# A graph-network block: the batches in another order, some with three groups, and b2 added by a matmul

## The chip, the cores and the metric

One core of a Trainium2 chip runs the whole program. The metric is device time in microseconds (us), from one launch, the median of several runs.

## The reference

6250 nodes with 256 features, 106250 edges with 96 features, sorted by their destination node. Cut to what is computed:

```python
h0   = relu(layernorm(x))                              # 6250 x 256
out1 = segment_sum(edge, dst)                          # 6250 x 96
out2 = segment_max(edge, dst)                          # 0 where a node has no edge
out3 = out1 / max(count, 1)
h    = concat([h0, out1, out2, out3, u[0]], axis=1)    # 256 + 3*96 + 64 columns
h    = relu(h @ W1 + b1) @ W2 + b2                     # hidden layer: 1024
y    = x + (h + h0)
```

All data is float32.

## The kernel before

**Tiles and slots.** Each of the 128 partitions owns 49 consecutive nodes. The kernel counts their edges at the start and sorts each partition's nodes by degree, so that tile 0 holds every partition's node of lowest degree and tile 48 that of highest. Tables `LOW` and `CAP` hold, per tile, the lowest and highest degree expected. A tile's edges come by two indirect DMAs on GpSimd (POOL): the first k1 = LOW edges from the start of the node's run, and k2 = CAP - LOW ending at its end. The two overlap where a node has fewer edges than CAP, so for the sums the second part is multiplied by a 0/1 mask, one ScalarE instruction for each edge slot (`mask`, L388). For the maxima the overlap does no harm.

**Groups and batches.** One or two tiles with the same LOW and CAP form a group; it uses one of two edge buffers (`ell`, `es`), group g the buffer g % 2. `BATCHES` (L44) lists the groups of each batch, one or two; a batch has two to four tiles. The gather of group g + 2 waits until the tree of group g is done (`gather_group`, L311).

**Trees.** VectorE adds and takes maxima by halving: `tree_head` (L716) adds the unmasked slots onto the masked ones, `tree_mid` (L739) does the first halving, `tree_tail` (L746) the rest into `cat`. ScalarE then writes the means (`means`, L421). Each tile of `cat` is transposed by TensorE into the PSUM tile `tps` (`transposes`, L503), of which there is one. ScalarE copies it rounded to `inh` (`in_hi`, L430) and VectorE the remainder to `inl` (`in_lo`, L823); only then may the next tile be transposed.

**Layers.** Layer 1 (L517) and layer 2 (L538) work on 8 chunks of 128 hidden units for each batch, in three passes that split float32 into a high and a low part: high x high, high x low of the weights, low x high. One chunk of layer 1 is 13 matmuls with as many columns as the batch has nodes; one of layer 2 is 6 matmuls of 128x256 for each two tiles. ScalarE applies Relu twice (`relu`, L402: L407 in full into `hf`, L409 rounded into `hh`), VectorE subtracts (`lo`, L816). Relu of chunk C waits for lo of chunk C - 1.

**Order.** There is no planner. Each engine's order is written out by hand as a loop over stages s and chunks m (PE L555, DVE L866, ACT L452, POOL L349). In stage s, TensorE multiplies batch s, and the others prepare batch s + 1: at which m each piece stands in the queues of ScalarE and VectorE is given by the `if m ==` lines. Transposes of a batch's tiles stand behind the chunks m = 2, 3, 5 and 6 (`TRANS_AT`). On VectorE the b2 vector, copied to all 128 partitions at the start (L251), is added to x in `residual` (L832, second loop, L843); `output` (L846) adds the PSUM result and POOL scatters it (`scatter`, L318).

The start-up before stage 0 (SP L233, ACT L367 to L381, PE L491 to L501, DVE L573 to L711) counts the edges, sorts, loads and splits the weights. W2 is loaded into a part of edge buffer 0, so that the third gather waits for w2l (L878).

Of the kernel before, what the change touches and what calls it, by code (L numbers as in the profile page):

```python
# [13 lines left out]
P = 128  # L14


def gnn_block(nc, x, dst, edge, u, W1, b1, W2, b2, out):
# [3 lines left out]
    N, D = x.shape  # L21
# [22 lines left out]
    BATCHES = [[(4, 5)], [(6, 7)], [(8, 9), (44,)], [(10, 11), (45,)], [(12, 13), (46,)], [(14, 15), (47,)], [(16, 17), (48,)],  # L44
               [(18, 19), (42, 43)], [(20, 21), (40, 41)], [(22, 23), (38, 39)], [(24, 25), (36, 37)], [(26, 27), (34, 35)],
               [(28, 29), (32, 33)], [(0, 1), (2, 3)], [(30, 31)]]
# [16 lines left out]
    assert all(len(gs) <= 2 for gs in BATCHES)  # L63
# [44 lines left out]
    b2b = sbuf("b2b", [P, D])  # L108
# [40 lines left out]
    u0, b1c = sbuf("u0", [G, 1]), sbuf("b1c", [P, HC])  # L149
    junkd, junka = ([catf[:, a + 304 * i:a + 304 * (i + 1)] for i in range(2)] for a in (1216, 1824))  # L150
# [33 lines left out]
    thr_ready, act_counts, dve_counts = S("thr_ready"), S("act_counts"), S("dve_counts")  # L184
# [4 lines left out]
    dve_step, dve_turn, mb_step, t1_step = S("dve_step"), S("dve_turn"), S("mb_step"), S("t1_step")  # L189
# [41 lines left out]
    with nc.Block() as block:  # L231

        @block.sync  # L233
        def _(sp):
# [16 lines left out]
            sp.dma_start(b2b[:, :], b2.rearrange("(a d) -> a d", a=1).broadcast_to([P, D])).then_inc(c_in, 16)  # L251
# [115 lines left out]
        def _(act):  # L367
# [13 lines left out]
            act.activation(w2h[:, :, :], raw2.rearrange("p (c d) -> p c d", d=D), ACT.Copy).then_inc(w_hi, 1)  # L381

# [69 lines left out]
            for s in range(-1, NB):  # L452
                b = s + 1
                n, gs, ahead = width(b) if b < NB else 0, groups_in(b), groups_in(b + 1)
                for m in range(HC):
                    if m == 1:
                        for k in range(min(n, 1)):
                            norm(b, k)
                    if m == 2:
                        for k in range(1, min(n, 2)):  # L460
                            norm(b, k)
                        if n:
                            means(gs[0])
                    if m == 3:
                        in_high(b, 0)
                        for k in range(2, n):
                            norm(b, k)
                    if m == 4:
                        in_high(b, 1)
                    if m == 5 and len(gs) > 1:  # L470
                        means(gs[1])
                    if m == 6:
                        in_high(b, 2)
                    if m == 7:
                        in_high(b, 3)
                    if s >= 0:
                        if s * HC + m == 0:
                            act.wait_ge(bias_set, 1)
                        relu(s * HC + m)
                    if m == 0 and len(gs) > 1:  # L480
                        mask(gs[1], 1, 2)
                    if m == 6 and ahead:
                        root(b + 1)
                    if 4 <= m < 7 and ahead:
                        mask(ahead[0], m - 4, 3)
                    if m == 7 and len(ahead) > 1:
                        mask(ahead[1], 0, 2)

        @block.tensor
        def _(pe):  # L490
# [5 lines left out]
            pe.wait_ge(c_in, 64)  # L496
# [41 lines left out]
            def layer2(C):  # L538
                b, m = C // HC, C % HC
                n = width(b)  # L540
                if m == 0:
                    if b >= 2:
                        pe.wait_ge(evac_done, evac_count(b - 2))
                pe.wait_ge(hi_done, C + 1)
                for j in range(n):
                    for wt in (w2h, w2l):
                        pe.matmul(ybank(b, j)[:, j % 2 * D:(j % 2 + 1) * D], hh[C % 3][:, ks(j)], wt[:, m, :],  # L547
                                  start=(m == 0 and j % 2 == 0 and wt is w2h), stop=False, skip_group_check=True)
# [24 lines left out]
        def _(dve):  # L573
# [23 lines left out]
            V.tensor_tensor(out=t1[:, :], in0=lowrow[:, :], in1=caprow[:, :], op=ALU.subtract).then_inc(t1_step, 1)  # L597
            V.tensor_scalar(out=last1[:, :], in0=lowrow[:, :], scalar1=-1.0, scalar2=float(NE), op0=ALU.mult, op1=ALU.add)
            V.memset(badw[:, 1:4, :], 0.0)
            dve.wait_ge(t1_step, 1)  # L600
            V.tensor_scalar(out=last2[:, :], in0=t1[:, :], scalar1=float(NE), scalar2=None, op0=ALU.add)
            dve.wait_ge(seam_in, 16)
# [229 lines left out]
            def residual(b):  # L832
# [6 lines left out]
                last.then_inc(dve_step, 1)  # L839
                dve.wait_ge(dve_step, next(step))  # L840
                for j in range(0, n, 2):
                    w = min(2, n - j)
                    last = V.tensor_tensor(out=xr[:, b % XS, j:j + w, :], in0=xr[:, b % XS, j:j + w, :], in1=b2b[:, None, :].broadcast_to([P, w, D]), op=ALU.add)  # L843
# [22 lines left out]
            for s in range(-1, NB + 1):  # L866
                b = s + 1
                n, gs = (width(b), g_of[b]) if b < NB else (0, [])
                for m in range(HC):
# [6 lines left out]
                    if m == 1 and s < 0:  # L876
                        dve.wait_ge(w_hi, KC // 2 + 2)
                        V.tensor_tensor(out=w2l[:, :, :], in0=raw2.rearrange("p (c d) -> p c d", d=D), in1=w2h[:, :, :], op=ALU.subtract).then_inc(w_lo, 1)  # L878
# [9 lines left out]
                    if m == 4:  # L888
                        in_low(b, 1)
                        if len(gs) > 1:  # L890
                            tree_tail(gs[1])
                    if m == 5:
                        if s + 2 < NB:
# [33 lines left out]
```

## Time and profile before

| | us |
|---|---|
| median of 3 runs | 577.4 (576.6 to 577.92) |
| the profiled execution | 576.6 |
| its span, first to last instruction | 574.4 |
| TensorE matmuls busy | 481.2 (84%) |
| VectorE busy | 470.0 (82%) |
| ScalarE busy | 351.0 (61%) |
| GpSimd busy | 242.0 (42%) |
| mean granted TensorE clock | 0.978 |

The busy shares are means over the whole span, start-up included. PE is TensorE, DVE VectorE, ACT ScalarE, POOL GpSimd, SP SyncE. A row of the trace gives a start and a duration in us, the engine and the line of the program, the tile written and those read, and in brackets the idle time before it with what ended it. The end of a matmul is modelled, and those in a row overlap, so the distance between starts is the better measure of what one costs.

### The profile page before, as it was taken

What the parts mean: (1) busy time and instruction counts of PE and PEld (TensorE: products, weight loads), DVE (VectorE), ACT (ScalarE), POOL (GpSimd) and SP (SyncE); (2) the same over time, 40 slices, a digit from 0 to 9 for tenths busy, and PEclk for the clock granted to TensorE, in tenths of its full rate; (3) what the DMA queues carried; (4) which work ended last, traced back from release to release, by engine and by line L of the source; (5) the groups of instructions that cost most, each with busy time, mean ns of one, the idle gap of its engine ahead of it and who ended that gap; (6) DMA issues with size and microseconds to landing.
All of it is one profiled execution on the core that took longest, in us unless ns stands there. A gap on an engine that the chain in (4) does not pass through costs nothing.

```text
span 574.4 us, 8775 instructions
## 1 busy us (share of the span) xinstructions
PE 481.2 (84%) x3016; PEld 443.3 (77%) x3016; DVE 470.0 (82%) x888; ACT 351.0 (61%) x951; POOL 242.0 (42%) x251
## 2 busy tenths in 40 slices
PE   0020569889999999877999999999999999999991
PEld 0020559889999899867988888888888888888991
DVE  4896768898998999989999998999989889793220
ACT  0934638676768586684856757667577685743330
POOL 2055430716182746645277274571752714202021
PEclk9999979898999999998999999999999999999997
DMA  2935430525253454733446245441550524001010
GB/s 79 287 97 172 139 132 2 171 100 181 100 165 142 152 182 141 246 105 126 157 147 212 70 137 193 151 167 66 184 199 15 158 90 156 34 0 38 1 38 18
DMA packets 18836, 71.12 MB, mean 124 GB/s; under 512 B 4571, under 2 KB 5755, under 8 KB 18776
## 3 DMA queue, kind: packets, MB, share of 16 engines
q0 software_dynamic: 15408, 65.72, 34.1%
q1 hardware_dynamic: 3378, 4.79, 2.8%
q8 instruction: 24, 0.39, 0.3%
q14 instruction: 26, 0.21, 0.1%
HBM read 64.09 MB, written 6.85 MB: 124 GB/s over the span
## 4 chain that ended last, share of the span: by engine, by line
PE 60%; DVE 15%; DMA 8%; ACT 7%; issue 5%; POOL 3%; SPq 0%; DVEq 0%; POOLq 0%; ACTq 0%
PE l1ps L527 24%; PE l1ps L531 12%; PE yps L547 11%; DVE work L736 9%; DMA work<-in_edge_attr,idx 6%; PE yps L551 6%; PE tps L512 3%; PE l1ps L536 3%; ACT work L398 3%; POOL work L308 2%; ACT cat L373 2%; DVE cat L736 1%; POOL out_y L322 1%; DMA work<-in_dst 1%; DVE inl L825 1%
## 5 line engine op out<-in xcount | busy, mean ns | idle before, releaser
L308 POOL DMA_INDIRECT work<-in_edge_attr,idx x98 | 118.4, 1208 | 202.5 <-DVE cat L736 153.3
L527 PE MATMUL l1ps<-inh,w1h 128*128 128x512 f32 (+2 forms) x480 | 173.8, 368 | 2.1 <-ACT hh L409 1.4
L527 PE MATMUL l1ps<-inh,w1l 128*128 128x512 f32 (+2 forms) x480 | 169.3, 359 | 0.0
L736 DVE TENSOR_TENSOR work<-work 128x768 f32<-128x768 f32 (+14 forms) x174 | 151.4, 902 | 1.1
L407 ACT ACTIVATE hf<-l1ps,b1e 128x512 f32<-128x512 f32 (+2 forms) x120 | 72.6, 605 | 108.2 <-PE l1ps L536 108.0
L398 ACT ACTIVATE work<-work,mk 128x96 f32<-128x96 f32 x435 | 122.5, 367 | 26.3 <-DMA work<-in_edge_attr,idx 26.0
L531 PE MATMUL l1ps<-inl,w1h 128*128 128x512 f32 (+2 forms) x480 | 112.9, 358 | 0.0
L821 DVE TENSOR_TENSOR hl<-hf,hh 128x512 fp32r<-128x512 f32 (+2 forms) x120 | 71.3, 594 | 42.8 <-ACT hh L409 37.1
L527 PEld LDWEIGHTS l1ps<-inh,w1h 128*128 128x128 f32 x480 | 92.7, 193 | 10.5 <-issue 2.0
L322 POOL DMA_INDIRECT out_y<-xr,oidx x49 | 68.3, 1393 | 77.1 <-DVE xr L852 63.0
L527 PEld LDWEIGHTS l1ps<-inh,w1l 128*128 128x128 f32 x480 | 93.0, 194 | 7.8
L547 PE MATMUL yps<-w2h,hh 128*128 128x256 f32 x392 | 98.5, 282 | 0.0
L547 PE MATMUL yps<-w2l,hh 128*128 128x256 f32 x392 | 98.1, 281 | 0.0
L531 PEld LDWEIGHTS l1ps<-inl,w1h 128*128 128x128 f32 x480 | 85.6, 193 | 10.3
L547 PEld LDWEIGHTS yps<-w2h,hh 128*128 128x128 f32 x392 | 74.3, 190 | 2.6
L547 PEld LDWEIGHTS yps<-w2l,hh 128*128 128x128 f32 x392 | 74.4, 190 | 2.4
L409 ACT ACTIVATE hh<-l1ps,b1e 128x512 fp32r<-128x512 f32 (+2 forms) x120 | 72.0, 600 | 0.0
L725 DVE TENSOR_TENSOR work<-work 128x1344 f32<-128x1344 f32 (+15 forms) x52 | 71.1, 1367 | 0.9
L551 PE MATMUL yps<-w2h,hl 128*128 128x256 f32 x392 | 66.2, 282 | 2.5 <-DVE hl L821 2.5
L301 POOL DMA_INDIRECT xr<-in_x,nid x49 | 51.3, 1047 | 36.1 <-DVE nid L643 21.5
L512 PE MATMUL tps<-ident,cat 128*128 128x128 f32 x196 | 31.3, 284 | 41.5 <-ACT cat L427 38.4
L512 PEld LDWEIGHTS tps<-ident,cat 128*128 128x128 f32 x196 | 22.7, 145 | 44.9 <-DVEq L786 34.5
(126 smaller groups left out, 478.5 us busy)
## 6 DMA issues: line engine op xcount, KB each, us to landing
work<-in_L_gnn_W SPq DMA_DIRECT2D x3, 1024.0 KB, 7.4
work<-in_edge_attr,idx POOLq DMA_INDIRECT x98, 5.3
xr<-in_x,nid POOLq DMA_INDIRECT x49, 4.0
out_y<-xr,oidx POOLq DMA_INDIRECT x49, 3.1
work<-in_dst SPq DMA_DIRECT2D x1, 415.0 KB
dstp<-in_dst SPq DMA_DIRECT2D x1, 415.0 KB
work<-in_L_gnn_W SPq DMA_DIRECT2D x3, 128.0 KB, 7.5
xr<-in_L_gnn_W SPq DMA_DIRECT2D x1, 256.0 KB, 11.1
```

The source lines that it names most:

```text
L308: pool.indirect_dma_start(out=ell[g % 2][:, at:at + kk * F], out_offset=None, in_=edge, in_offset=bass.IndirectOffsetOnAxis(ap=idx[:, a + ...
L322: pool.indirect_dma_start(out=out, out_offset=bass.IndirectOffsetOnAxis(ap=oidx[:, i:i + 1], axis=0), in_=xr[:, b % XS, k, :], in_offset=None,
L398: last = act.activation(es[g % 2][:, at * F:(at + 1) * F], ell[g % 2][:, src:src + F], ACT.Copy, scale=mk[:, a + j, e:e + 1])
L407: act.activation(hf[C % 2][:, 0:cols], l1ps[C % 2][:, 0:cols], ACT.Relu, bias=b1e[:, m:m + 1])
L409: act.activation(hh[C % 3][:, 0:cols], l1ps[C % 2][:, 0:cols], ACT.Relu, bias=b1e[:, m:m + 1]).then_inc(hi_done, 1)
L512: pe.transpose(tps[:, ks(c)], cat[:, k, ks(c)], ident[:, :])
L527: pe.matmul(ps, wt[:, c, ks(m)], inh[b % 2][:, c, 0:cols], start=(c == 0 and wt is w1h), stop=False)
L531: pe.matmul(ps, w1h[:, c, ks(m)], inl[b % 2][:, c, 0:cols], start=False, stop=False)
L547: pe.matmul(ybank(b, j)[:, j % 2 * D:(j % 2 + 1) * D], hh[C % 3][:, ks(j)], wt[:, m, :], start=(m == 0 and j % 2 == 0 and wt is w2h), stop ...
L551: last = pe.matmul(ybank(b, j)[:, j % 2 * D:(j % 2 + 1) * D], hl[C % 3][:, ks(j)], w2h[:, m, :], start=False, stop=(m == HC - 1), skip_gro ...
L736: return V.tensor_tensor(out=slots(buf, n, per, 0, size // 2) if out_ is None else out_, in0=slots(buf, n, per, 0, size // 2), in1=slots(b ...
L821: V.tensor_tensor(out=hl[C % 3][:, 0:cols], in0=hf[C % 2][:, 0:cols], in1=hh[C % 3][:, 0:cols], op=ALU.subtract).then_inc(lo_done, 1)
```

## The change

1. `BATCHES` gets another order and another pairing: 14 batches instead of 15. Two of them, (10,11),(45),(48) and (12,13),(46),(47), have three groups. The queues of ScalarE and VectorE get places for a third group.
2. b2 is no longer added by VectorE. A row of ones times a row of b2 (high part in partition 0, low part in partition 32, zeros between) is the first matmul into each output bank, ahead of layer 2's first chunk. What this needs is set up in the start-up.

```diff
-    BATCHES = [[(4, 5)], [(6, 7)], [(8, 9), (44,)], [(10, 11), (45,)], [(12, 13), (46,)], [(14, 15), (47,)], [(16, 17), (48,)],
-               [(18, 19), (42, 43)], [(20, 21), (40, 41)], [(22, 23), (38, 39)], [(24, 25), (36, 37)], [(26, 27), (34, 35)],
-               [(28, 29), (32, 33)], [(0, 1), (2, 3)], [(30, 31)]]
+    BATCHES = [[(4, 5)], [(6, 7)], [(8, 9), (44,)], [(28, 29), (30, 31)], [(26, 27), (32, 33)], [(0, 1), (2, 3)],
+               [(24, 25), (34, 35)], [(10, 11), (45,), (48,)], [(22, 23), (36, 37)], [(12, 13), (46,), (47,)], [(20, 21), (38, 39)],
+               [(18, 19), (40, 41)], [(16, 17), (42, 43)], [(14, 15)]]
...
-    b2b = sbuf("b2b", [P, D])
+    b2x, onesb = sbuf("b2x", [33, 2 * D], f32r), sbuf("onesb", [33, P], f32r)
...
 SyncE
-            sp.dma_start(b2b[:, :], b2.rearrange("(a d) -> a d", a=1).broadcast_to([P, D])).then_inc(c_in, 16)
+            for i in range(2):
+                sp.dma_start(b2s[:, i * D:(i + 1) * D], b2.rearrange("(a d) -> a d", a=1).broadcast_to([33, D])).then_inc(c_in, 16)
...
 ScalarE, start-up, behind w2h
+            act.wait_ge(c_in, 80)
+            act.wait_ge(b2_clear, 1)
+            for r in (0, 32):
+                last = act.activation(b2x[r:r + 1, :], b2s[r:r + 1, :], ACT.Copy)
+            last.then_inc(w_hi, 1)
...
 ScalarE, stages
                     if m == 6:
+                        if len(gs) > 2:
+                            means(gs[2])
                         in_high(b, 2)
...
+                    if m in (3, 4) and len(gs) > 2:
+                        mask(gs[2], m - 3, 2)
                     if m == 6 and ahead:
                         root(b + 1)
-                    if 4 <= m < 7 and ahead:
-                        mask(ahead[0], m - 4, 3)
+                    first = 4 if len(gs) < 3 else 5
+                    if first <= m < 7 and ahead:
+                        mask(ahead[0], m - first, 7 - first)
...
 TensorE
-            pe.wait_ge(c_in, 64)
+            pe.wait_ge(c_in, 80)
...
                 if m == 0:
                     if b >= 2:
                         pe.wait_ge(evac_done, evac_count(b - 2))
+                    for j in range(0, n, 2):
+                        w = min(2, n - j) * D
+                        pe.matmul(ybank(b, j)[:, 0:w], onesb[:, :], b2x[:, 0:w], start=True, stop=False, skip_group_check=True)
                 pe.wait_ge(hi_done, C + 1)
                 for j in range(n):
                     for wt in (w2h, w2l):
                         pe.matmul(ybank(b, j)[:, j % 2 * D:(j % 2 + 1) * D], hh[C % 3][:, ks(j)], wt[:, m, :],
-                                  start=(m == 0 and j % 2 == 0 and wt is w2h), stop=False, skip_group_check=True)
+                                  start=False, stop=False, skip_group_check=True)
...
 VectorE, start-up
+            V.memset(b2x[:, :].bitcast(f32), 0.0).then_inc(b2_clear, 1)
+            V.memset(onesb[:, :].bitcast(f32), 0.0).then_inc(dve_step, 1)
+            dve.wait_ge(dve_step, next(step))
             V.tensor_scalar(out=last2[:, :], in0=t1[:, :], scalar1=float(NE), scalar2=None, op0=ALU.add)
+            for r in (0, 32):
+                V.memset(onesb[r:r + 1, :].bitcast(f32), 1.0)
...
 VectorE, residual
-                last.then_inc(dve_step, 1)
-                dve.wait_ge(dve_step, next(step))
-                for j in range(0, n, 2):
-                    w = min(2, n - j)
-                    last = V.tensor_tensor(out=xr[:, b % XS, j:j + w, :], in0=xr[:, b % XS, j:j + w, :], in1=b2b[:, None, :].broadcast_to([P, w, D]), op=ALU.add)
                 last.then_inc(xb_done, 1)
...
 VectorE, stages
                     if m == 1 and s < 0:
-                        dve.wait_ge(w_hi, KC // 2 + 2)
+                        dve.wait_ge(w_hi, KC // 2 + 3)
+                        V.tensor_tensor(out=b2x[32:33, :], in0=b2s[32:33, :], in1=b2x[32:33, :], op=ALU.subtract)
...
                         if len(gs) > 1:
                             tree_tail(gs[1])
+                        if len(gs) > 2:
+                            tree_head(gs[2])
                     if m == 5:
+                        if len(gs) > 2:
+                            tree_mid(gs[2])
+                            tree_tail(gs[2])
                         if s + 2 < NB:
                             moments(s + 2)
```

## Rows read from the trace of the kernel before

**Rows 1.** The page, part 1: busy us, share of the span, instructions.

```profile
PE 481.2 (84%) x3016; PEld 443.3 (77%) x3016; DVE 470.0 (82%) x888; ACT 351.0 (61%) x951; POOL 242.0 (42%) x251
```

**Rows 2.** The chain that ended last: start us, us, what.

```profile
145.89 1.41 PE l1ps L527 x8
149.25 1.41 PE l1ps L527 x8
...
434.12 1.87 PE l1ps L527 x8
438.57 1.87 PE l1ps L527 x8
443.56 1.87 PE l1ps L527 x8
```

**Rows 3.** Timeline of ScalarE: the first Relu of stages 1, 2, 3 and 8.

```profile
94.45 0.48 ACT L407 ACTIVATE hf<-l1ps,b1e 128x256 f32<-128x256 f32 x1
...
121.28 0.56 ACT L407 ACTIVATE hf<-l1ps,b1e 128x384 f32<-128x384 f32 x1
...
151.58 0.58 ACT L407 ACTIVATE hf<-l1ps,b1e 128x384 f32<-128x384 f32 x1 [0.45 <-PE l1ps L536]
...
319.33 0.69 ACT L407 ACTIVATE hf<-l1ps,b1e 128x512 f32<-128x512 f32 x1 [0.58 <-PE l1ps L536]
```

**Rows 4.** Timeline of TensorE, then busy time by window (PE, PEld, DVE, ACT, POOL, clock).

```profile
268.72 0.63 PE L512 MATMUL tps<-ident,cat 128*128 128x128 f32 x4 [2.97 <-ACT cat L427]
...
269.00:275.00 6.00, 6.00 (x34) 6.00 (x32) 4.96 (x15) 4.39 (x14) 4.48 (x6) 0.72 0.82 260
272.00:273.00 1.00, 1.00 (x5) 1.00 (x4) 1.00 (x3) 0.00 (x0) 0.89 (x1) 0.50 0.93 366
```

**Rows 5.** VectorE's groups by line and shape: busy us, mean ns, idle before.

```profile
L736 DVE TENSOR_TENSOR work<-work 128x384 f32<-128x384 f32 x41 | 22.5, 550 | 0.1
...
L843 DVE TENSOR_TENSOR xr<-xr,b2b 128x512 f32<-128x512 f32 x22 | 14.6, 689 | 0.5
...
L736 DVE TENSOR_TENSOR work<-work 128x1920 f32<-128x1920 f32 x5 | 10.8, 2161 | 0.0
```

**Rows 6.** Timeline of the start-up, VectorE, ScalarE and GpSimd.

```profile
10.20 0.18 DVE L599 MEMSET badw<- 128x150 f32 x1
...
15.73 0.38 DVE L611 TENSOR_SCALAR_CACHE_REDUCE cat<-xr,thr 128x160 f32<-128x160 int32 x1 [2.79 <-DMA xr<-dstp,rowi]
...
45.37 4.35 ACT L398 ACTIVATE work<-work,mk 128x96 f32<-128x96 f32 x16 [11.12 <-DMA work<-in_edge_attr,idx]
...
62.01 0.94 POOL L308 DMA_INDIRECT work<-in_edge_attr,idx  x1 [7.07 <-DVE w2l L878]
```

**Rows 7.** Timeline of ScalarE at the end of stage 1.

```profile
119.67 1.71 ACT L398 ACTIVATE work<-work,mk 128x96 f32<-128x96 f32 x6 [1.69 <-DMA work<-in_edge_attr,idx]
```

**Rows 8.** Timeline of stage 10; the first row is the chain's.

```profile
391.86 1.87 PE l1ps L527 x8
...
394.38 0.69 DVE L821 TENSOR_TENSOR hl<-hf,hh 128x512 fp32r<-128x512 f32 x1
...
408.83 0.69 ACT L407 ACTIVATE hf<-l1ps,b1e 128x512 f32<-128x512 f32 x1 [1.46 <-PE l1ps L536]
409.42 0.68 ACT L409 ACTIVATE hh<-l1ps,b1e 128x512 fp32r<-128x512 f32 x1
...
417.70 1.40 DVE L792 BATCH_NORM_STATS2 stats<-xr 128x6 f32<-128x256 f32 x4
...
419.63 0.69 DVE L821 TENSOR_TENSOR hl<-hf,hh 128x512 fp32r<-128x512 f32 x1
...
424.50 0.60 PE L512 MATMUL tps<-ident,cat 128*128 128x128 f32 x4
```

**Rows 9.** Four gathers of one group in stage 10: timeline of GpSimd, time to landing.

```profile
417.32 1.33 POOL L308 DMA_INDIRECT work<-in_edge_attr,idx  x1 [1.54 <-DVE cat L736]
...
421.47 0.95 POOL L308 DMA_INDIRECT work<-in_edge_attr,idx  x1 [0.30 <-issue]
...
DMA to landing us min/median/max: 4.9/6.2/6.4
```

## What I predict

> **Words used.** A stage s is the 8 chunks in which TensorE multiplies batch s while the other engines prepare batch s+1; m (0 to 7) is the chunk. "Batch width" is its number of 128-node tiles. A group is one or two tiles whose edges are gathered, masked and reduced together.
>
> **What bounds the kernel now.** I read the page's busy shares first, then the waits of TensorE in order of time, then the first Relu of each stage, then one late stage instruction by instruction. TensorE is busy 84% of the span and VectorE 82% [rows 1], so neither share decides; it differs by stage. In the chain that ended last, layer 1 of a four-tile chunk starts at 434.12 and the next at 438.57: 4.45 us; with one tile's transposes between, 4.99 us (438.57 to 443.56), so a tile's transposes cost 0.54. A three-tile chunk starts at 145.89 and the next at 149.25: 3.36 us [rows 2]. That is 1.11 and 1.12 us per tile: width itself saves TensorE nothing. A stage that is all TensorE takes 8 x 4.45 + 4 x 0.54 = 37.8 us for four tiles after four, 8 x 3.36 + 3 x 0.54 = 28.5 for three after three.
>
> Stages start (first Relu) at 94.45 (s = 1), 121.28 (s = 2), 151.58 (s = 3) and 319.33 (s = 8) [rows 3]. Stages 2 to 7 take 319.33 - 121.28 = 198.05 us, and hold TensorE work of 4 x 28.5 + (28.5 + 0.54) + 37.8 = 180.8. So 17.2 us are waits there and what follows them: a three-tile stage prepares a batch with the big tiles 44 to 48, and VectorE's sums of edges are longer than the matmuls that should cover them. From stage 8 on TensorE has no wait: 37.8 us each. That sets the order of worth: before stage 8 VectorE work costs time, after it TensorE work does.
>
> A wait costs more than itself when it is long. Before 268.72 TensorE stood for 2.97 us, and from 269 to 275 the granted clock was 0.72 on average, with seconds at 0.50 (1.2 instead of 2.4 GHz): 0.28 x 6 = 1.7 us lost on top [rows 4].
>
> **1. The b2 add leaves VectorE.** L843 goes: 22 adds of 512 at 0.69 us and five of 256, 16.7 us of VectorE [rows 5]. From stage 8 on this is free time on an engine that is not the bound: worth nothing there. In stages 1 and 2 it gives up to 1.1 us each.
>
> **2. It comes to TensorE.** Per pair of tiles one matmul of 512 columns into the same bank: two for each of 10 four-tile batches, 1.5 for the three-tile one, one for each of three two-tile ones: 24.5. It has 33 rows instead of 128, which no row shows; bounds are 0 (it lies in a wait) and 0.47 (at half clock). I take the layer 1 price, 1.87/8 = 0.234 us [rows 2]: 5.7 us in all. About 1 us of it lies in the early VectorE-bound stages; 0.47 in each four-tile stage is on the path. The Trainium skill (TensorE: Matmul & The Clock Gate, section Back-to-back issue gap) has a sustained 131 ns per matmul of 512 columns in real streams. By that the sum would be 24.5 x 0.131 = 3.2 us. The trace's layer 1 with the same 512 columns and 4-byte type keeps 0.234, which decides.
>
> **3. Start-up.** SyncE issues two broadcasts to 33 partitions instead of one to 128; TensorE's bias matmuls and ScalarE's two copies of one row wait for the fifth. ScalarE afterwards idles 11.12 us for the first edge gather [rows 6], which hides the copies (0 to 1.3 us: two of the longest Relu). VectorE gets two memsets, two small ones and a wait; the nearest, 150 columns, is 0.18 us, so 0.4 to 1.2 us, and 2.79 us of idling for the window DMA follows [rows 6]. Only the subtraction of b2's low half, ahead of w2l, is late: up to 0.69 us on the third gather (62.01 [rows 6]), which is not used for 20 us. Sum 0 (up to 0.7).
>
> **4. The new order.** 14 batches instead of 15; the narrow stages 3 to 6 vanish. Stages 0 and 1 keep their batches. In stage 1 the next batch's second group is (30,31), four gathers, instead of (45), two. The mask of (45) already waits (1.69 us) and Relu 16 starts the moment it ends, 121.28 [rows 3, 7]; two more issues at about 1.25 us each make stage 1 2.4 us longer (0 to 4). In stage 2 VectorE has the trees of (28,29), (30,31), 22 slots a tile. A VectorE add costs 0.147 us and 1.049 ns per element (550 ns at 384, 2161 at 1920 [rows 5]); a group with a slots in all does adds over (2a - 2) x 96 elements a tile. So (30,31) takes 42 x 192 x 1.049 ns + 11 x 0.147 = 10.1 us, (45) 60 x 96 x 1.049 ns + 11 x 0.147 = 7.7: +2.4. The mid and tail of (28,29) against (10,11) add 1.0, the head of (26,27) 0.8, the fourth tile's low part, moments and masks 1.2, less 1.1 for b2: +4.3, of which 0.4 at the end is caught up. Stage 2: 30.3 + 3.9 = 34.2 us; TensorE alone 29.0.
>
> After that all is four tiles on four: stages 3 to 11, nine at 37.8 + 0.47 = 38.3. New stages 2 to 11: 34.2 + 344.4 = 378.6. They do what stages 2 to 12 did: 198.05 + 5 x 37.8 = 387.05. So -8.45. The last two stages add 0.47 + 0.23 of b2 matmuls, stage 1 its 2.4. Sum without part 5: **-5.4 us**. The last batch has two tiles as before, so the tail stays.
>
> **5. Two batches with three groups** (stages 6 and 8): (10,11),(45),(48) and (12,13),(46),(47). I lay this stage out against the late stage of the trace, in us from its first layer 1 matmul at 391.86 [rows 8]. There VectorE takes up its first lo at 2.5 (394.38), Relu 3 runs from 17.0 to 18.25, and the last tile's transposes start at 32.6 (424.50), now 33.1 with b2.
> - ScalarE: mask of (48) in two halves after Relu 3 and 4. One mask is 4.35/16 = 0.272 us [rows 6], ten are 2.8. First half to 21.05, then tile 1's high copy to 21.65, Relu 4 22.0 to 23.3, second half to 26.1.
> - VectorE: tile 1's low part at 21.65 to 22.3; tail of (45), 3.15, to 25.45; head of (48) from 26.1 (its masks) to 28.3; lo 4 to 29.0; mid and tail of (48), 20 slot-widths halved down to one and the sum beside it, 7.5, to 36.4; moments 1.93 (417.70 to 419.63 [rows 8]) to 38.4; lo 5 to 39.1. Only now the low part of tile 2, to 39.8.
> - ScalarE again: after Relu 5 (28.15) it takes the next batch's mask, whose gather started with the tree of (45) at 25.5. In the trace four gathers issue over 4.2 us and the last lands about 6 us later [rows 9], so 35.7. The masks end at 37.6; only behind them stand the means of (48), the high copy of tile 2 and Relu 6. That is 38.9, just as late.
> - TensorE: the transposes of tile 3 use the one PSUM tile that tile 2's low part must release: 39.8 instead of 33.1. **Gap 6.7 us**, and behind it the next layer 1.
> For (46),(47) the same steps have 17 masks and 35 slots: tree to 35.2, high copy to 38.4, low part to 39.1, gap 6.0. Both exceed the 2.97 us at which the clock fell, so 1.7 each again. Sum 6.7 + 6.0 + 3.4 = **+16.1 us**. Bounds: VectorE without any wait after Relu 3 has 18.2 us of work up to that point, ending at 36.5, a gap of 3.4; nothing, if VectorE came in early; and 8 each at most. Later stages don't give it back, as TensorE is their bound.
>
> **Total.** -5.4 + 16.1 = +10.7: the profiled span of 574.4 becomes 585.1. Its run took 576.6, the median of the runs is 577.4; I add the difference to the median: **588 us**.
>
> **Rivals.**
> - *A, the three-group stall is hidden* (0.18). The stages' neighbours have VectorE slack, and if its lead reaches over the stage, TensorE sees nothing: 577.4 - 5.4 = 572.0. Against it: VectorE is already 2.5 us late at the start of a late stage, as every lo waits for that chunk's Relu and so no lead can be built up.
> - *B, only the excess of VectorE work counts* (0.10). In stage 6 VectorE has trees 5.6 + 7.7 + 9.7, lo 5.5, low parts 3.4, residual 1.4, output 1.4, moments 1.9, scales 1.1, next head 3.1: 40.8 against 38.3, in stage 8 40.6: +4.8, so 576.8, no change that can be told. For it: an engine that is late in one chunk can catch up in the next. Against: the stall hangs on the order within the stage, not on the sum.
> - *C, the front pays more* (0.12). The larger gathers come sooner than the narrow stages can cover: stage 2's masks of (26,27) and (32,33) wait behind gathers of 42 and 46 slots, 2.5 us in each of stages 1 and 2: 593.
> - The forecast has 0.60.
>
> **Numbers.** 588 is the likeliest. Downward the range reaches to the 3.4 us gaps without clock loss (577.4 - 5.4 + 6.4 = 578.4) and B, and up to C: 574.5 to 594. A difference of 0.2% is about what a measurement can tell: faster is A and a part of B, 0.21; within 0.2% most of B, 0.08; slower 0.71.
>
> **What would show it.** In the trace after: stages of 38.3 us from the fourth batch on; TensorE idle for 5 to 7 us ahead of a transpose in exactly two stages, released by the low part of the tile before, with the clock at half behind it; POOL's gather for the next batch landing while ScalarE idles in front of a mask there; the b2 matmuls at 0.23 us a piece. I am wrong if those two stages take under 40 us (A or B), or if stage 2 takes over 37 us (C), or if gaps appear in the two-group stages.

## The result, and the profile after

The changed kernel takes 592.28 us (median of four runs, 590.99 to 593.11) against 577.22 for the kernel before on the same chip: ratio 1.0259, interval 1.0235 to 1.0282. It is slower by 15 us where 10.7 were forecast; the range held it. The profiled execution took 595.76 us with a span of 593.7, 3.5 us above the median and longer than any of the four, so its stalls are read with that in mind.

The page's busy shares, where [rows 1] had PE 481.2 and DVE 470.0, and three of its groups (line, engine, operation, busy us, mean ns of one, idle before it):

```profile
PE 493.6 (83%) x2937; PEld 434.0 (73%) x2937; DVE 455.1 (77%) x846; ACT 348.5 (59%) x935; POOL 246.2 (41%) x251
...
L557 PE MATMUL yps<-b2x,onesb 33*128 33x512 f32 x24 | 9.3, 453 | 0.0
...
L547 PE MATMUL l1ps<-inr,w1r 96*128 96x512 f32 x80 | 31.5, 393 | 0.0
```

VectorE lost 14.9 us of work and TensorE gained 12.4. The b2 matmul (L557) is listed with a longer mean than a layer 1 matmul of as many columns (L547), though it has fewer rows, 33 against 96.

First Relu of stages 0 to 3 and of the stage behind each three-group stage, from ScalarE's timeline (start us, us), as in [rows 3]:

```profile
71.29 0.46 ACT L413 ACTIVATE hf<-l1ps,b1e 128x256 f32<-128x256 f32 x1
...
97.04 0.47 ACT L413 ACTIVATE hf<-l1ps,b1e 128x256 f32<-128x256 f32 x1
...
125.51 0.56 ACT L413 ACTIVATE hf<-l1ps,b1e 128x384 f32<-128x384 f32 x1
...
158.29 0.67 ACT L413 ACTIVATE hf<-l1ps,b1e 128x512 f32<-128x512 f32 x1
...
323.23 0.69 ACT L413 ACTIVATE hf<-l1ps,b1e 128x512 f32<-128x512 f32 x1 [1.05 <-PE l1ps L547]
...
361.84 0.69 ACT L413 ACTIVATE hf<-l1ps,b1e 128x512 f32<-128x512 f32 x1 [1.33 <-PE l1ps L547]
...
409.37 0.69 ACT L413 ACTIVATE hf<-l1ps,b1e 128x512 f32<-128x512 f32 x1 [0.80 <-PE l1ps L547]
```

Worked through to the end of the span, the profile after divides like this (before: 37.8 us for a late four-tile stage):

| stretch | before, us | after, us | difference |
|---|---|---|---|
| up to the first Relu | 69.5 | 71.3 | +1.8 |
| stages 0 and 1 | 51.8 | 54.2 | +2.5 |
| stages 2 to 12 before, 2 to 11 after | 387.1 | 400.0 | +12.9 |
| of these, stage 2 | 30.3 | 32.8 | |
| of these, stages 6 and 8 | | 50.0 and 47.5 | |
| last full stage | 35.2 | 36.1 | +0.9 |
| the rest | 30.8 | 32.1 | +1.3 |

The stages beside 6 and 8 take 37.7 to 39.8 us, most of them 38.6. Stages 6 and 8, those with three groups in preparation, are 11.4 and 8.9 us above that: 20 us, more than the 19.3 us by which the profiled span grew.

Stage 6 in order of time, TensorE's row first, then ScalarE, VectorE and GpSimd, from the timeline of the kernel after (start us, us, what, in brackets the idle time before and what ended it):

```profile
312.37 1.08 PE L523 MATMUL tps<-ident,cat 128*128 128x128 f32 x4 [8.57 <-DVE inl L843]
...
293.11 0.69 DVE L843 TENSOR_TENSOR inl<-tps,inh 128x512 fp32r<-128x512 f32 x1 [3.08 <-ACT inh L440]
...
294.14 2.76 ACT L404 ACTIVATE work<-work,mk 128x96 f32<-128x96 f32 x10
...
297.02 2.93 POOL L309 DMA_INDIRECT work<-in_edge_attr,idx  x1 [8.35 <-DVE cat L754]
...
299.73 6.58 DVE L754 TENSOR_TENSOR work<-work 128x1920 f32<-128x1920 f32 x8
...
300.26 2.47 POOL L309 DMA_INDIRECT work<-in_edge_attr,idx  x1 [0.30 <-issue]
...
304.29 1.32 POOL L309 DMA_INDIRECT work<-in_edge_attr,idx  x1 [0.30 <-issue]
...
306.81 0.26 DVE L754 TENSOR_TENSOR cat<-work 128x96 f32<-128x96 f32 x1
307.14 1.41 DVE L810 BATCH_NORM_STATS2 stats<-xr 128x6 f32<-128x256 f32 x4
...
308.55 1.97 ACT L404 ACTIVATE work<-work,mk 128x96 f32<-128x96 f32 x7 [9.86 <-DMA work<-in_edge_attr,idx]
...
309.07 0.69 DVE L839 TENSOR_TENSOR hl<-hf,hh 128x512 fp32r<-128x512 f32 x1
...
310.43 0.33 ACT L432 ACTIVATE cat<-cat,rc 128x64 f32<-128x64 f32 x1
...
310.93 0.57 ACT L440 ACTIVATE inh<-tps 128x512 fp32r<-128x512 f32 x1
...
311.53 0.69 DVE L843 TENSOR_TENSOR inl<-tps,inh 128x512 fp32r<-128x512 f32 x1 [1.76 <-ACT inh L440]
```

Read it from the bottom up. The last transposes wait for the low part of tile 2 (311.53), which waits for that tile's high copy on ScalarE (310.93). The copy stands in ScalarE's queue behind the means of the third group and behind the next batch's mask (308.55), and that mask waited 9.86 us for its gather, whose four parts took from 297.02 to 305.61, 8.6 us, to be issued. VectorE, meanwhile, without idle time in its rows until then, ends the third group's tree at 307.1, does moments and lo 5, and comes up to the low part at 309.8. Two queues are thus late together, ScalarE by 1.76 us more than VectorE. Stage 8 has the same picture, with a gap of 6.78 us in TensorE's timeline:

```profile
399.17 1.09 PE L523 MATMUL tps<-ident,cat 128*128 128x128 f32 x4 [6.78 <-DVE inl L843]
```

Windows of stage 6: start and end, length, busy us of PE, PEld (weight loads), DVE, ACT, POOL, then granted clock, DMA share, GB/s:

```profile
303.80:312.37 8.57, 0.00 (x1) 0.03 (x1) 6.53 (x20) 3.82 (x12) 5.32 (x7) 0.73 0.81 270
312.37:316.00 3.63, 3.63 (x11) 3.06 (x12) 2.51 (x5) 3.19 (x11) 3.02 (x3) 0.50 0.91 346
```

TensorE stands, then works for 3.6 us at a clock of 0.50, which is 1.2 instead of 2.4 GHz and half of that time lost. [Rows 4] showed the same behind 2.97 us.

Against the text ahead of the prediction one thing has to be put right: it has the Relu of a chunk wait for the lo of the chunk before. The code waits for the lo of two chunks before. No term of the sum changes by it, since the low part of tile 2 stands behind lo 5 in VectorE's own queue.

### The profile page after: what moved, and what is told of

It reads as the page before. It is cut to its first block and busy times, and to the rows that moved or that the text cites. A ratio compares the mean times of both kernels' runs of the same rounds, so it can differ in the third digit from the quotient of the medians.

```text
span 593.7 us, 8528 instructions
## 1 busy us (share of the span) xinstructions
PE 493.6 (83%) x2937; PEld 434.0 (73%) x2937; DVE 455.1 (77%) x846; ACT 348.5 (59%) x935; POOL 246.2 (41%) x251
## 5 line engine op out<-in xcount | busy, mean ns | idle before, releaser
L538 PE MATMUL l1ps<-inh,w1h 128*128 128x512 f32 (+2 forms) x448 | 169.5, 384 | 0.8 <-ACT inh L440 0.8
L538 PE MATMUL l1ps<-inh,w1l 128*128 128x512 f32 (+2 forms) x448 | 164.9, 374 | 0.0
L754 DVE TENSOR_TENSOR work<-work 128x384 f32<-128x384 f32 (+17 forms) x174 | 151.5, 903 | 1.1
L413 ACT ACTIVATE hf<-l1ps,b1e 128x512 f32<-128x512 f32 (+2 forms) x112 | 70.7, 631 | 119.8 <-PE l1ps L547 115.3
L839 DVE TENSOR_TENSOR hl<-hf,hh 128x512 fp32r<-128x512 f32 (+2 forms) x112 | 70.1, 626 | 55.4 <-ACT hh L415 46.4
L538 PEld LDWEIGHTS l1ps<-inh,w1h 128*128 128x128 f32 x448 | 87.5, 195 | 12.3 <-issue 1.2
L538 PEld LDWEIGHTS l1ps<-inh,w1l 128*128 128x128 f32 x448 | 87.5, 195 | 11.3
L542 PEld LDWEIGHTS l1ps<-inl,w1h 128*128 128x128 f32 x448 | 80.9, 194 | 14.9
L523 PE MATMUL tps<-ident,cat 128*128 128x128 f32 x196 | 32.1, 290 | 48.9 <-ACT cat L433 29.8
L415 ACT ACTIVATE hh<-l1ps,b1e 128x512 fp32r<-128x512 f32 (+2 forms) x112 | 70.1, 625 | 0.0
L302 POOL DMA_INDIRECT xr<-in_x,nid x49 | 53.6, 1095 | 36.4 <-DVE nid L661 21.8
L843 DVE TENSOR_TENSOR inl<-tps,inh 128x512 fp32r<-128x512 f32 x49 | 33.8, 689 | 43.5 <-ACT inh L440 32.7
```

The source lines that it names most:

```text
L413: act.activation(hf[C % 2][:, 0:cols], l1ps[C % 2][:, 0:cols], ACT.Relu, bias=b1e[:, m:m + 1])
L415: act.activation(hh[C % 3][:, 0:cols], l1ps[C % 2][:, 0:cols], ACT.Relu, bias=b1e[:, m:m + 1]).then_inc(hi_done, 1)
L538: pe.matmul(ps, wt[:, c, ks(m)], inh[b % 2][:, c, 0:cols], start=(c == 0 and wt is w1h), stop=False)
L542: pe.matmul(ps, w1h[:, c, ks(m)], inl[b % 2][:, c, 0:cols], start=False, stop=False)
L754: return V.tensor_tensor(out=slots(buf, n, per, 0, size // 2) if out_ is None else out_, in0=slots(buf, n, per, 0, size // 2), in1=slots(b ...
L839: V.tensor_tensor(out=hl[C % 3][:, 0:cols], in0=hf[C % 2][:, 0:cols], in1=hh[C % 3][:, 0:cols], op=ALU.subtract).then_inc(lo_done, 1)
```

## The experiments

Times are medians, ratios are to the kernel before on the same chip, and a difference between two kernels is the difference of their ratios times 577 us. Stage lengths and gaps are read from the profiled executions. "Gap" is TensorE's idle time ahead of the last transposes in stages 6 and 8. The first five kernels came within 1.6 us of the time expected of them; where a later one did not, it is said.

**The new order alone.** The kernel before with the new batches and the places for a third group; b2 stays on VectorE. Against the kernel after:

```diff
-    for j in range(0, n, 2):
-        pe.matmul(ybank(b, j)[:, 0:w], onesb[:, :], b2x[:, 0:w], start=True, ...)
+    V.tensor_tensor(out=xr[...], in0=xr[...], in1=b2b[...], op=ALU.add)
```

> The new order and the places for a third group alone; b2 is added by VectorE as before. Theory (the loss is the stall inside the two stages that prepare three groups, plus b2 matmuls at 0.43 us each on TensorE's path): the matmuls go, 10 stages x 0.84 and 0.4 at the end = -8.8 us; VectorE gets its b2 adds back, +0.7 in stage 1, +1.4 in stage 2; the two gaps ahead of a transpose stay at 8.6 and 6.8 us. 592.3 - 8.8 + 2.1 = 585.6 us. Rival (VectorE's sum of work is the bound of those two stages): each gets 1.4 us more with b2 back, 588.4 us and gaps that grow by 1.4.

585.2 us, ratio 1.0117 (1.010 to 1.0134). The stall is there without any b2 matmul, and nearly as long (7.27 and 6.95 us against 8.57 and 6.78); the two stages take 46.9 and 47.0 us beside 37.8 for the others:

```profile
309.22 1.09 PE L516 MATMUL tps<-ident,cat 128*128 128x128 f32 x4 [7.27 <-DVE inl L829]
```

So 9.1 us a stage belong to the third group: 7.1 of gap and 2.0 behind it, half clock and refilling together.

**The b2 matmuls alone.** The kernel after with the old batches.

```diff
+    BATCHES = [[(4, 5)], [(6, 7)], [(8, 9), (44,)], [(10, 11), (45,)], ... old order
```

> The old order with b2 as a matmul. Theory: in stages 7 to 13 TensorE is the bound, 7 x 0.84 plus 0.4 = +6.3 us; in stages 1 to 6 VectorE is, and loses 0.7 to 1.4 us of work a stage, together -5: 577.2 + 1.3 = 578.5 us. Rival (waits there hang on gathers and ScalarE, so VectorE's relief is worth nothing): all 15 batches pay, 577.2 + 11 = 588 us at most, 584 if half lies in waits. No gap over 3.5 us after stage 1 by either.

579.93 us, ratio 1.0025 (1.0006 to 1.0043), no gap over 3 us. The late stages take 38.62 to 38.66 instead of 37.8 us, five times about +0.86; stages 2 to 7 together take 193.8 instead of 198.05, so the relief of VectorE gives back 4.3 us there on top of what the b2 matmuls cost. Apart, the two edits cost 0.25% and 1.17%, together 2.59%: the new order takes away the narrow stages in which the relief was worth something. On the new order the same edit costs 1.42%, 8.2 us.

**128 rows.** The b2 matmul over 128 rows instead of 33, the added rows zero.

```diff
-    b2x, onesb = sbuf("b2x", [33, 2 * D], f32r), sbuf("onesb", [33, P], f32r)
+    b2x, onesb = sbuf("b2x", [P, 2 * D], f32r), sbuf("onesb", [P, P], f32r)
```

> The changed kernel, its row of ones and its b2 tile 128 rows high instead of 33, the rest zeros. Theory (a matmul of few rows takes the array in another shape and doesn't overlap with its neighbours' weight loads and streams): the pair of b2 matmuls drops from 0.84 to 0.47 us in a four-tile stage, 11 x 0.37 = -4.1 us, 588.2 us. Rival (the price is of the columns or of a switch to another bank, whatever the rows): no change, 592.3 us.

588.61 us, ratio 1.0176 (1.0159 to 1.0193): 4.8 us better than the kernel after. Two successive Relus with the two b2 matmuls and one tile's transposes between them, in stage 7 of this kernel:

```profile
328.97 0.69 ACT L413 ACTIVATE hf<-l1ps,b1e 128x512 f32<-128x512 f32 x1 [1.69 <-PE l1ps L547]
...
334.44 0.69 ACT L413 ACTIVATE hf<-l1ps,b1e 128x512 f32<-128x512 f32 x1 [1.46 <-PE l1ps L547]
```

and in the kernel after, stage 6:

```profile
282.12 0.69 ACT L413 ACTIVATE hf<-l1ps,b1e 128x512 f32<-128x512 f32 x1 [1.24 <-PE l1ps L547]
...
287.98 0.69 ACT L413 ACTIVATE hf<-l1ps,b1e 128x512 f32<-128x512 f32 x1 [1.46 <-PE l1ps L547]
```

5.47 against 5.86 us, and 4.99 without them [rows 2]. So a matmul of 512 columns costs 0.24 us with 128 rows, the layer 1 price, and 0.43 with 33. A four-tile stage says the same: 37.8, 38.28 and 38.65 us.

Where the 0.2 us go stands in the rows of the weight loads (PEld), stage 7 again. First the kernel after, where the last layer 1 matmul ahead of b2 starts at 331.70, then the one with 128 rows, where it starts at 328.54:

```profile
332.02 0.29 PEld L557 LDWEIGHTS yps<-b2x,onesb 33*128 33x128 f32 x2 [0.36 <-issue]
332.68 0.19 PEld L561 LDWEIGHTS yps<-w2h,hh 128*128 128x128 f32 x1 [0.37 <-issue]
```

```profile
328.54 0.42 PEld L557 LDWEIGHTS yps<-b2x,onesb 128*128 128x128 f32 x2
...
329.01 0.19 PEld L561 LDWEIGHTS yps<-w2h,hh 128*128 128x128 f32 x1
```

With 128 rows the load for b2 starts together with the matmul ahead of it. With 33 it starts 0.32 us behind that start, after 0.36 us without a load, and the next load of 128 rows waits in the same way (0.37 us) behind the b2 matmul. Every four-tile stage of both kernels shows these distances.

**The next batch's mask later.** In the two stages ScalarE masks the next batch behind Relu 6, and so behind tile 2's high copy.

```diff
-    first = 4 if len(gs) < 3 else 5
+    first = 4 if len(gs) < 3 else 6
```

> The changed kernel; in the two three-group stages ScalarE takes the next batch's masks after Relu 6 (all 14 at once) instead of after Relu 5 and 6, so that the means of the third group and the high copy of tile 2 no longer stand behind the wait for the gather. Theory: ScalarE's blocked queue ends only the last 1.8 us of the gap in stage 6 and 0.8 us in stage 8, as VectorE comes to the low part of tile 2 at 309.8 and 397.5 in any case; -2.6 us and 0 to 1 us of clock: 589.2 us, gaps of 6.8 and 6.0. Rival (the gather is what ends the stall, VectorE is early enough): the gaps shrink to under 3 us, 578 us. Other rival (VectorE alone): no change.

590.77 us, ratio 1.0213 (1.0196 to 1.0231), gaps 6.68 and 5.86 us: 2.7 us better than the kernel after in all. ScalarE is now early (its means start at 306.24); VectorE alone holds the low part back:

```profile
306.24 0.35 ACT L432 ACTIVATE cat<-cat,rc 128x64 f32<-128x64 f32 x1 [8.38 <-DVE cat L754]
...
306.27 1.40 DVE L810 BATCH_NORM_STATS2 stats<-xr 128x6 f32<-128x256 f32 x4
...
308.20 0.69 DVE L839 TENSOR_TENSOR hl<-hf,hh 128x512 fp32r<-128x512 f32 x1
308.81 0.68 DVE L843 TENSOR_TENSOR inl<-tps,inh 128x512 fp32r<-128x512 f32 x1
...
309.64 1.09 PE L523 MATMUL tps<-ident,cat 128*128 128x128 f32 x4 [6.68 <-DVE inl L843]
```

None of VectorE's rows has idle time in brackets. The gather was the last wait to end; taking it away uncovers the next one 1.9 us earlier, and most of the gap remains.

**The smaller tile third.** On top of that, (45) and (46) become the third groups in place of (48) and (47).

```diff
-    [(10, 11), (45,), (48,)] ... [(12, 13), (46,), (47,)]
+    [(10, 11), (48,), (45,)] ... [(12, 13), (47,), (46,)]
```

> As e4_mask_later, and the two single groups change places, so that the third group is the small one: (10,11),(48),(45) and (12,13),(47),(46). In e4_mask_later VectorE goes without a pause from the tree of (48) over the moments to the low part of tile 2, which ends 6.7 us late. Theory (VectorE's chain behind the third group's masks sets the gap): (45) has 13 masks instead of 20 and 31 slots instead of 40, its mid and tail take 5.5 instead of 7.5 us, and the masks end about 1.2 us sooner: gap in stage 6 from 6.7 to 3.9, in stage 8 (46 for 47) from 5.9 to 4.8; 590.8 - 3.9 = 586.9 us. Rival (only the sum of VectorE's work in the stage counts): the sum is the same, no change, 590.8.

587.3 us, ratio 1.0161 (1.0141 to 1.0181), 3.0 us better.

```profile
307.45 0.82 PE L523 MATMUL tps<-ident,cat 128*128 128x128 f32 x4 [3.97 <-DVE inl L843]
...
390.94 1.09 PE L523 MATMUL tps<-ident,cat 128*128 128x128 f32 x4 [4.47 <-DVE inl L843]
```

The two gaps together shrink by 4.1 us, the time by 3.0.

**Moments later.** On top, the moments of the batch after next (1.9 us of VectorE) go behind tile 2's low part in the two stages.

```diff
-    if s + 2 < NB: moments(s + 2)            # m == 5
+    if s + 2 < NB and len(gs) < 3: moments(s + 2)
+    # m == 6, behind in_low(b, 2): moments(s + 2) if len(gs) > 2
```

> As e5_small_third, and in the two stages the moments of the batch after next (1.9 us of VectorE) come behind the low part of tile 2 instead of ahead of it. Theory: the gap shrinks by the 1.9 us, to about 2.0 and 2.9, and where it falls under 2 us the clock is not lost either: 586.9 - 3.8 - 0 to 3.4 = 581.5 us. Rival (sum of work): no change from e5_small_third.

584.13 us, ratio 1.0113 (1.0096 to 1.013), gaps 2.53 and 2.72 us. The 2.8 us do not show in stage 6, which takes 44.7 us after 44.4, but in stage 7, 37.2 after 38.6: a late first Relu moves the mark between two stages, and from here on the pairs are best read together (6 and 7: 81.9 after 83.0; 8 and 9: 82.4 after 84.5). The 581.5 us hoped for were missed by 2 to 3 us, and the hope that the clock would stay up failed: behind both gaps it fell to 0.50, with about 1.7 us lost each time.

**All of it, b2 on TensorE with 128 rows.** On top, 128 rows, and tile 1's high copy goes ahead of the third group's masks on ScalarE.

```diff
+    if m == 3 and len(gs) > 2: in_high(b, 1)   # ahead of mask(gs[2], ...)
```

> As e6_moments_later, b2's matmul with 128 rows, and in the two stages the high copy of tile 1 ahead of the third group's masks. Theory: -4.1 us for the rows as in e3_b2_128rows, -0.5 to -1 us of gap in each stage for the copy (VectorE waited 3.1 us for it in the changed kernel, but its next step, the head of the third tree, waits for the masks anyway): 581.5 - 4.1 - 1.4 = 576 us, about the time of the kernel before. Rival: without the stall the stages fall to 38.3 us at once, 571 us.

580.74 us, ratio 1.005 (1.0034 to 1.0065): 3.6 us better, where the expectation had 5.5 and 576 us. The gaps stay at 2.52 and 2.74 us, so the earlier high copy wins nothing that shows there; the rows account for the gain.

**All of it, b2 on VectorE.** The same scheduling on the kernel with the new order alone.

> As e7_fixed_b2_pe with b2 added by VectorE as in the kernel before. Theory: no b2 matmuls, 12 x 0.47 = -5.6 us; VectorE's 1.4 us more per stage cost +2 in stages 1 and 2 and up to 1 in each three-group stage, as it stands behind tile 2's low part: 576 - 5.6 + 3 = 573.5 us, faster than the kernel before. Rival (the three-group stages are now bound by VectorE's sum, 42.2 against 37.8 us, which the next stage doesn't take up): 576 or more.

577.95 us, ratio 1.000 (0.9988 to 1.0012), gaps as in the one before (2.52 and 2.72 us). With both stalls down to 2.6 us the new order neither gains nor loses, and b2 on TensorE costs 2.9 us on top even with full rows. The theory's 573.5 us were missed; the rival's 576 or more fits.

**The last transposes a chunk later.** In the two stages the transposes of the last tile go to m = 7, and the means of the third group, the low part of tile 2 and the next batch's mask are placed around them.

```diff
-    if s + 1 < NB and m in TRANS_AT and ...
+    at = (2, 3, 5, 7 if s + 1 < NB and len(g_of[s + 1]) > 2 else 6)
+    # VectorE, m == 5: tree_mid(gs[2]); in_low(b, 2); m == 6: tree_tail(gs[2]); moments
+    # ScalarE, m == 7: means(gs[2]); in_high(b, 3); mask(ahead[0], 0, 1)
```

> As e8_fixed_b2_dve, and in the two three-group stages: the last tile's transposes behind chunk 7 instead of 6; tile 2's high copy and low part ahead of the third group's means and tail; its means ahead of Relu 7; the next batch's masks behind Relu 7, and those of its second group in chunks 0 and 1 of the next stage. Theory (what is left is a wait for the third group's tree in front of the transposes, 2.5 and 2.7 us, and the slow clock behind it): TensorE finds the tree done when it comes there, and waits only for one high copy at the stage's start: stages 6 and 8 go from 43.4 and 44.4 to about 39 us, 577.9 - 9.5 = 568.5 us. Rival (VectorE's sum in these stages is the bound, 42.2 us): 43 us each whatever the order, 577 us.

575.14 us, ratio 0.9939 (0.9925 to 0.9952): 0.6% faster than the kernel before. The stall is gone, but only 3.5 us came of it where 9.5 were expected; the rival (no change) missed too. From the timelines of TensorE, then of ScalarE and VectorE:

```profile
305.79 0.60 PE L525 MATMUL tps<-ident,cat 128*128 128x128 f32 x4
...
307.18 0.51 PE L540 MATMUL l1ps<-inh,w1h 128*128 128x512 f32 x1 [0.69 <-ACT inh L433]
...
322.73 0.63 PE L525 MATMUL tps<-ident,cat 128*128 128x128 f32 x4 [1.90 <-ACT cat L426]
```

```profile
307.60 3.83 ACT L397 ACTIVATE work<-work,mk 128x96 f32<-128x96 f32 x14
...
311.46 2.99 DVE L739 TENSOR_TENSOR work<-work 128x1344 f32<-128x1344 f32 x2 [0.45 <-ACT work L397]
```

Stages 6 and 8 take 39.55 us instead of 43.4 and 44.35, but stages 7 and 9 now take 40.7 and 40.3 instead of 37.6 and 37.2. Of 8.7 us won in the two, 6.1 come back there, in part as a wait for means that come late; in pairs, 81.1 became 80.2 and 81.6 became 79.9. Two causes fit: the tree of the next batch starts late, behind 14 masks (the last two rows), or VectorE simply carries a backlog.

**The same, b2 on TensorE.** The edit on the 128-row kernel.

> The same, with b2 as a matmul of 128 rows (as in e7_fixed_b2_pe). Theory: stages 6 and 8 at 39.5 us; 12 x 0.47 us of matmuls on TensorE's path, against 2 us that VectorE gets in stages 1 and 2: 572 us. Rival (with the stall gone the relief of VectorE counts in every stage): below e9_late_transpose_dve.

577.57 us, ratio 0.9993 (0.9981 to 1.0006), 3.1 us above its partner, so the rival falls, and 572 was too low. With the stall out of the way the b2 matmuls use up all that the new order brings.

**A light batch ahead of the heavy ones.** On the one with b2 on VectorE, (0,1),(2,3) comes before (28,29),(30,31) and (26,27),(32,33).

```diff
-    [(28, 29), (30, 31)], [(26, 27), (32, 33)], [(0, 1), (2, 3)],
+    [(0, 1), (2, 3)], [(28, 29), (30, 31)], [(26, 27), (32, 33)],
```

> As e9_late_transpose_dve, with (0,1),(2,3) as the fourth batch, ahead of (28,29),(30,31) and (26,27),(32,33). Theory (stages 1 and 2 are bound by gathers of 44 slots a group, which now have 30): the mask at the end of stage 1 waits less, -1 to -2 us there, and VectorE's trees in stage 2 are 0.9 us shorter, but ScalarE has 46 masks instead of 28: 568.5 - 2 = 566.5 us. Rival (masks on ScalarE take the gather's place): no change or +1.

577.77 us, ratio 0.9985 (0.9976 to 0.9994): 2.6 us worse than without it. TensorE's waits in stages 1 and 2 grow; this one was 1.96 us before the move:

```profile
115.63 0.63 PE L525 MATMUL tps<-ident,cat 128*128 128x128 f32 x4 [3.16 <-ACT cat L426]
```

and that in stage 2 is 3.49 us, after 2.77. Stage 1 takes 30.2 us instead of 28.9, stage 3 38.7 instead of 37.1; only stage 2 gains, 0.7 us. The theory behind this move falls; other orders of the first batches were not tried.

**Masks in two halves.** The mask of the next batch half behind Relu 6 and half behind Relu 7, so that its tree can start earlier.

```diff
+    if m == 6 and len(gs) > 2: mask(ahead[0], 0, 2)
-    mask(ahead[0], 0, 1)     # m == 7
+    mask(ahead[0], 1, 2)
```

> As e9_late_transpose_dve; the next batch's 14 masks are no longer one block of 3.8 us behind Relu 7 in the two three-group stages, but half behind Relu 6 (ScalarE idles 4.3 us there) and half behind Relu 7. In e9 the stages after, 7 and 9, are 2.9 and 2.5 us too long, and VectorE's head of the next tree waits 0.45 us for the masks. Theory (stages 7 and 9 are late because the masks end late): the head starts 1.5 to 2 us sooner and the stages lose 1.5 us each: e9's ratio of 0.9939 becomes 0.989, 572 to 574 us. Rival (VectorE's own backlog from the three-group stage makes them late, 42.2 us of work against 37.8): no change from e9.

574.46 us, ratio 0.9936 (0.9923 to 0.995), the same as without it.

```profile
293.56 2.15 DVE L741 TENSOR_TENSOR work<-work 128x1248 f32<-128x1248 f32 x2 [0.95 <-ACT work L397]
...
310.66 2.94 DVE L741 TENSOR_TENSOR work<-work 128x1344 f32<-128x1344 f32 x2
...
321.88 0.63 PE L527 MATMUL tps<-ident,cat 128*128 128x128 f32 x4 [1.31 <-ACT cat L426]
```

The tree starts 0.8 us earlier and waits for no mask, yet stage 7 still takes 40.4 us and the transposes still wait. Stages 6 and 7 together get 1.1 us shorter, 8 and 9 not at all, where 1.5 each were expected; and behind the 1.31 us wait the clock stayed at 1.00, while behind the 1.90 us of the kernel without this edit it was 0.66 over 4 us, which is 1.4 us. That speaks for the backlog, and the rows show it: from 293.56, the head of the third group's tree, VectorE works without a pause in its rows to the end of the next batch's tree at 321.0, for whose means the transposes wait. It is a backlog of that stretch and not of the whole: over stages 6 and 7, 79.1 us, VectorE is busy for 73.1 and TensorE for 76.3.

## Why the prediction held, and where it did not

- **What bounds it.** Right. Ahead of the wide stages VectorE's work costs time, later TensorE's: the kernel with b2 alone shows both signs in one run, -4.3 us in stages 2 to 7 and +0.86 in each late stage.
- **Part 1, the relief of VectorE.** "Up to 1.1 us each" in stages 1 and 2. Beside the kernel with the new order alone, the kernel after is 0.2 us shorter in stage 1 and 2.4 in stage 2, with the two b2 matmuls already paid, and 1.0 longer in stage 3. On the old order the relief reached 4.3 us net; the new one has few stages left where it counts.
- **Part 2, the b2 matmul.** This is the term with the largest error. 0.234 us was taken, the layer 1 price, with 0.47 as the upper bound; it costs 0.43. For 24.5 of them that is 10.5 instead of 5.7 us. The step that failed is the nearest row: same columns and same type, but 128 and 96 rows instead of 33. The Trainium skill (TensorE: Matmul & The Clock Gate, section Why this matters for your kernels) has a single matmul over 32 rows take the same time as one over 128; by that the price would have been 0.234, and the run with 128 rows differs by 4.8 us. The measurement decides for 33 rows; 32, the page's case, were not run.
- **Part 3, start-up.** 0 to 0.7 us; the first Relu came 1.8 us later. Most of it is in the records of GpSimd, VectorE and ScalarE:

```profile
11.97 1.84 POOL L294 DMA_INDIRECT xr<-dstp,rowi  x1 [8.45 <-DMA dstp<-tail]
...
16.92 0.38 DVE L629 TENSOR_SCALAR_CACHE_REDUCE cat<-xr,thr 128x160 f32<-128x160 int32 x1 [3.04 <-DMA xr<-dstp,rowi]
...
46.95 4.35 ACT L404 ACTIVATE work<-work,mk 128x96 f32<-128x96 f32 x16 [10.36 <-DMA work<-in_edge_attr,idx]
```

  The window gather takes 1.84 us to issue, after 1.23, VectorE takes up its data at 16.92 instead of 15.73, and the first mask starts at 46.95 instead of 45.37 [rows 6]. The new memsets lie in VectorE's wait for that gather, which is 3.04 us even with them (2.79 before). The kernel with b2 alone has the same memsets, issues that gather in 1.12 us and has its first Relu at 70.1; the kernels with the new order and b2 on VectorE have it at 70.2 to 70.6, all with b2 on TensorE at 70.1 to 71.3. So most of the 1.8 us differs from run to run and is not the edit's; what lengthens that gather stays open.
- **Part 4, the new order.** Stage 1 got 1.6 us longer (2.4 forecast), stage 2 took 32.8 us (34.2). Both were taken too dear, by 0.8 and 1.4 us. The four-tile stages were 38.65 instead of 38.3, all of it the b2 price.
- **Part 5, three groups.** Right in mechanism and place: exactly stages 6 and 8, released by the low part of tile 2, at half clock behind it, a mask waiting for its gather at the same time. The forecast had ScalarE and VectorE late together (38.9 and 39.1 in its own scale); the run with the mask later confirmed it, since taking one away won only 2.7 us. VectorE came to the low part when the forecast had it: TensorE reached the transposes at 303.8, 33.1 in its scale, so 309.8 is 39.1. ScalarE came 1.9 us later than forecast in the profile after, because the gather took 8.6 us to issue where the sum had 4.2; with the new order alone it took 7.7, and ScalarE was 0.5 us behind VectorE. The size was 8.4 and 7.7 us by the forecast, 9.1 and 9.2 us in the kernel with the new order alone, and 11.4 and 8.9 in the profile after. The gap itself was forecast as 6.7 and 6.0 and measured as 7.3 and 7.0 there; what follows a gap was set at 1.7 and is about 2.0.
- **Total.** By medians 4.4 us were missing. The b2 price accounts for 4.1 (21 matmuls lie in the stages where the forecast put them on the path, each 0.2 dearer), the three groups for 2.2 (18.3 in the kernel with the new order alone, against 16.1), start-up for about 1; stages 1 and 2 were taken 2.2 too dear. That gives 5.1, 0.7 too much, which is within the interval of the ratio, 1.3 us to either side. The range held the time with some luck: its upper end of 594 was set for rival C, which did not happen, and without the errors in stages 1 and 2, which went the other way, the miss would have been 2.2 us larger.
- **The rivals.** A and B fall with the two stages at 47 to 50 us. B had VectorE's sum right in stage 6 (40.8; 41.0 us measured) and its effect wrong, as the order within the stage set the stall; once that was removed, stages 7 and 9 became 3.0 and 3.1 us longer. C falls: stage 2 took 32.8 us, not above 37, and the new time being nearer to its 593 than to 588 comes from the b2 price.

## What to carry to other kernels

Lay the added work out along one stage, queue by queue, and look for two queues that are late together: removing the wait that ends last then wins only the distance to the next. Price moved work on the engine that receives it in its own shape, few rows included, and test the parts of a change apart, since two edits of 0.25% and 1.2% cost 2.6% together when one takes away the slack on which the other lived. A stall removed by order leaves the sum of work as it was; look for its return one stage later.

## What the runs showed of the hardware

- An fp32r matmul of 512 columns over 33 rows costs the stream 0.43 us, over 128 rows 0.24. The group listing shows it more weakly (453 against 396 ns), since its ends are modelled; the distance between Relus and the stage lengths are what carry it. That the number of rows does it is shown, and so is the place: the loads of 33 rows and the one behind them did not start together with the matmul ahead of them (0.36 and 0.37 us without a load), those of 128 did, and the 96 rows of layer 1 (L547) show no such wait either. Why is not shown, and 32 rows were not tried.

```profile
L557 PE MATMUL yps<-b2x,onesb 128*128 128x512 f32 x24 | 7.9, 396 | 0.0
```

- A gap of 7 us costs 2 more behind it, mostly at a granted clock of 0.50. Shorter gaps came out either way. The two kernels of "all of it" both have a gap of 2.52 us in stage 6; over the 4 us behind it the clock was 1.00 with b2 on TensorE (first row) and 0.60 with b2 on VectorE (second):

```profile
303.78:307.78 4.00, 4.00 (x22) 3.42 (x23) 3.51 (x12) 2.47 (x10) 3.19 (x3) 1.00 0.89 296
...
303.81:307.81 4.00, 4.00 (x14) 3.39 (x15) 3.90 (x13) 2.47 (x10) 3.19 (x3) 0.60 0.89 278
```

  A gap of 2.90 us in stage 2 with the new order alone was followed by 1.00, one of 1.90 us in stage 7 with the late transposes by 0.66 over 4 us. What decides it is not shown.
- With b2 on VectorE, stage 6 took 5.6 us more than 37.8: 2.5 are the gap and 1.6 the clock (0.4 of 4 us). A part of the rest lies at the stage's end, where its last masks waited 1.18 us for a gather ahead of the next first Relu.
